# A Mamba block with a gated feed-forward: the last state of the first half of the channels leaves TensorE for VectorE

## The chip, the cores and the metric

The kernel runs on one core of a Trainium2 chip. The metric is device time in microseconds (us) of one execution: 1154.04 us, the median of three runs (1153.87 to 1154.09).

## The reference, cut to what matters

For 2 batches of 1024 tokens with 512 features, the input is layer-normalised, passed through a selective scan block and, beside it, through a gated feed-forward with dequantised weights; the output is `x + scan_block * silu(feed_forward)`. The part at issue is the scan over 16 states for 1024 channels:

```
h_n(t) = exp(dt(t) * A_n) * h_n(t-1) + dt(t) * B_n(t) * x(t)      for each channel and state n
y(t)   = sum over n of C_n(t) * h_n(t)                            for each channel
out    = (y + D * x) * silu(z)                                    then a product with out_proj
```

C_n(t) depends on the token and the state, D on the channel.

## The kernel before, in words

Each batch runs in two halves of four channel blocks (128 channels on the partitions, 1024 tokens along them). In a half, the 16 states follow one another. For each state and each block GpSimd multiplies `dtx` (dt times x) with B's row, which a broadcast load has put into `bn` (`input`, L627); ScalarE writes exp(dt*A) into the PSUM buffer `psA` (`decay`, L732); VectorE scans (`scan`, L1253) into `hb`. With tokens along the partition's row, C_n(t) varies along the row, so the scanned tiles are turned: TensorE transposes them for a token block of 128 at a time into `psT` (`turn`, L991, four transposes for one of eight token blocks), where C_n(t) is one scalar per partition. VectorE multiplies two token blocks by it and adds them into `yT` (`add_y`, L1265 by way of the helper at L1103), ScalarE scales the other six into `yc` (L753), and GpSimd adds these into `yT` with an accumulating DMA (`gather_y`, L637). When a half is over, `turn_back` (L972) transposes `yT` back into `psT`, eight transposes a channel block; VectorE adds D times x to it (`add_skip`), multiplies by silu(z) (`times_z`, L1244), and the next half's first state may be scanned into the tile that held z.

A half is written out as 64 quarters (four a state; `QUARTERS`). In quarter p TensorE turns two token blocks of state p // 4 and then does the matmul steps that `steps_of` gives to this quarter: gate and up projections (L876), z (L1004), the down projection (L1015). VectorE's loop (L1331) scans block p % 4 of the next state in the same quarter, so that the last four quarters, 60 to 63, have no scan: there the last state is turned, and beside it TensorE makes the next half's dt (`dt_proj`, L961), ScalarE its softplus (L726) and VectorE its `dtx` (`drive`, L1217).

In the second half the last state is already handled otherwise (`ROWS = [NS, NS - 1]`): C's row of state 15 is loaded into `bn` (`"C"` in `SP_ORDER`), VectorE multiplies the four scanned tiles by it (L1234) and adds each to D times x (L1236, shown under L1103) in `last_state`; `add_skip` is then a plain addition (L1227). In the first half all 16 states are turned, the last one's eight token blocks all added by VectorE.

SyncE's queue issues the loads in the order of the list `SP_ORDER` and stops at each wait: `("C",)` C's row, `("N", 0)` and `("N", 1)` the rows of B for the next half's first two states, `("d", j, 0)` the stores of the feed-forward's output, `("back",)` the four loads of z into `hb`, `("F", 1)` the next half's second gate weights. The waits behind N are on counts of finished GpSimd products:

```
def load_b(n, t, h=h):
    sp.wait_ge(s_u, unit(b, h, n, 0) + 4)
    if n == 0 and h == 0 and b > 0:
        sp.wait_ge(s_hc, b * DH)
```

VectorE's order at the start of the second half is written out by hand: `add_skip(0)`, `times_z(0)`, `drive(1, 3)`, `add_skip(1)`, `scan(0, 0, 0)`, `times_z(1)`, `add_skip(2)`, `scan(0, 0, 1)`, and so on (L1308 to L1325). GpSimd's products for the first two blocks of the second half wait for `dtx` and B's row alone; from the third on they also wait for a scan to free the buffer `ub`.

Of the kernel before, what the change touches and what calls it, by code (L numbers as in the profile page):

```python
# [34 lines left out]
ALU = mybir.AluOpType  # L35
# [3 lines left out]
P = 128  # L39
# [32 lines left out]
REST = 6  # L72
ROWS = [NS, NS - 1]
TURNED = 127


def steps_of(p, h):
    if h == 0:
        steps, at, n = STEPS[:-REST], p, QUARTERS
    elif p < QUARTERS - 4:  # L80
        steps, at, n = STEPS[:TURNED], p, QUARTERS - 4
    else:
        steps, at, n = STEPS[TURNED:], p - (QUARTERS - 4), 4
    return steps[len(steps) * at // n:len(steps) * (at + 1) // n]


def rows_ahead(b, h):
    return b * sum(ROWS) + sum(ROWS[:h])


def ends(p, h):

    done = []
    for kind, i, s in steps_of(p, h):
        if kind != "d" and s % HK == HK - 1:
            done.append((kind, i, s // HK))
        if kind == "d" and s == IT - 1:
# [11 lines left out]

# [5 lines left out]
YD = TB - YA  # L115
Y_ORDER = [2, 0, 3, 4, 5, 1, 6, 7]


def y_order(n):
    return list(range(TB)) if n == NS - 1 else Y_ORDER  # L120


def y_pos(n, tb):
    return y_order(n).index(tb)


TD_HALF = [(NS - 1) * YD + TB, (NS - 1) * YD]
TC_HALF = (NS - 1) * YA
# [24 lines left out]
def build(nc, x, w_in, chan, w_x, w_dt, ln_w, w_out, gu_q, gu_s, dn_q, dn_s, lr_a, lr_b, out):  # L153
    ctx = ExitStack()
    with ctx:
# [170 lines left out]
        def t_group(b, h, n, tb):  # L326
            return rows_ahead(b, h) * TB + n * TB + tb

        def summed(b, h, n, tb):

            at = n * YD + tb if n < NS - 1 else (NS - 1) * YD + y_pos(n, tb)
            return b * sum(TD_HALF) + sum(TD_HALF[:h]) + at

        def by_dve(n, tb):

            return n == NS - 1 or tb < YD

# [91 lines left out]
        def _(sp):  # L429
# [39 lines left out]
            for b in range(NB):  # L469
# [30 lines left out]
                for h in range(HALVES):  # L500
                    def load_b(n, t, h=h):
                        sp.wait_ge(s_u, unit(b, h, n, 0) + 4)
                        if n == 0 and h == 0 and b > 0:
                            sp.wait_ge(s_hc, b * DH)
                        sp.dma_start(bn[:, t, :], ss_rows[b, bass.ds(n + R, 1), :].to_broadcast([P, L])).then_inc(s_B[t], 16)
# [33 lines left out]
                    for what in SP_ORDER:  # L539
# [8 lines left out]
                        elif what[0] == "C":  # L548
                            if h + 1 == HALVES:
                                sp.wait_ge(s_u, unit(b, h, NS - 1, 0) + 8)  # L550
                                sp.dma_start(bn[:, 0, :], ss_rows[b, E - 1:E, :].to_broadcast([P, L])).then_inc(s_crow, 16)
                        elif what[0] == "g":
# [38 lines left out]
                if b + 1 < NB:  # L591

                    sp.wait_ge(s_tfd, t_group(b, HALVES, 0, 0))
                    sp.wait_ge(s_ym, b * DH + DH)
                    load_small()
                    sp.wait_ge(s_yb, blk(b, HALVES, 0))
                    load_x(b + 1)
                    load_w_in(b + 1, 0)
                    load_w_in(b + 1, 1)
# [63 lines left out]
        def _(act):  # L663
# [16 lines left out]
            for b in range(NB):  # L680
# [40 lines left out]
                for h in range(HALVES):  # L721
# [17 lines left out]
                    def scale_y(n, tb):  # L739

                        act.wait_ge(s_tfd, t_group(b, h, n, y_pos(n, tb)) + 1)
                        if n == 0:
                            if h:
                                act.wait_ge(s_yb, blk(b, h, 0))
                            to = yT[:, tb, :]
                        else:
                            e, a = divmod(tb - YD, YG)
                            if 2 * n + e == 3 and a == 0:
                                act.wait_ge(s_ths[4], th_stored(b, h, 4, -1))
                            if 2 * n + e > 4:  # L750
                                act.wait_ge(s_yacc[1 - e], gathered(b, h, (2 * n + e - 3) // 2))
                            to = yc[:, ring(n, e), a, :]
                        act.activation(to, psT[:, y_pos(n, tb) % 2, :], ACT.Copy,  # L753
                                       scale=ssm[:, tb, R + NS + n:R + NS + n + 1]).then_inc(s_tcp, 1)
# [50 lines left out]
                    for p in range(QUARTERS):  # L805
# [12 lines left out]
                        for tb in Y_ORDER[2 * q:2 * q + 2]:  # L818
                            if n < ROWS[h] and not by_dve(n, tb):
                                scale_y(n, tb)  # L820
# [12 lines left out]
        def _(pe):  # L833
# [54 lines left out]
            for b in range(NB):  # L888
# [61 lines left out]
                for h in range(HALVES + 1):  # L950
# [25 lines left out]
                    def turn(n, t, tb):  # L976

                        at = y_pos(n, tb)
                        if at == 0:
# [3 lines left out]
                        if n > 0 or at > 1:  # L983
                            n0 = n if at > 1 else n - 1
                            tb0 = y_order(n0)[at - 2]
                            if by_dve(n0, tb0):
                                pe.wait_ge(s_tdve, summed(b, h, n0, tb0) + 1)
                            else:
                                pe.wait_ge(s_tcp, copied(b, h, n0, tb0) + 1)
# [59 lines left out]
                    for p in range(QUARTERS):  # L1049
                        n, q = p // 4, p % 4  # L1050
                        if n < ROWS[h]:
                            turn(n, n % 2, y_order(n)[2 * q])
                            turn(n, n % 2, y_order(n)[2 * q + 1])
                        if h + 1 < HALVES and n == NS - 1 and q + 1 < DH:
# [44 lines left out]
        def _(dve):  # L1099
# [68 lines left out]
            for b in range(NB):  # L1168
# [43 lines left out]
                for h in range(HALVES + 1):  # L1212
# [6 lines left out]
                    def add_skip(i):  # L1219

                        k, m = blk(b, h - 1, i), (h - 1) * DH + i
                        dve.wait_ge(s_yb, k + 1)
                        if h < HALVES:
                            stt(xc[:, m, :], xc[:, m, :], cc[:, m, DP:DP + 1], psT_row, ALU.mult, ALU.add).then_inc(s_ybr, 1)
                        else:
                            dve.wait_ge(s_ym, b * DH + i + 1)
                            dve.tensor_tensor(xc[:, m, :], xc[:, m, :], psT_row, ALU.add).then_inc(s_ybr, 1)  # L1227

                    def last_state(i):

                        k, m = b * DH + i, h * DH + i
                        dve.wait_ge(s_crow, 16 * b + 16)
                        dve.wait_ge(s_scan, unit(b, h, NS - 1, i) + 3)
                        dve.tensor_tensor(hb[:, DH + i, :], hb[:, DH + i, :], bn[:, 0, :], ALU.mult).then_inc(s_hc, 1)  # L1234
                        dve.wait_ge(s_hc, k + 1)
# [20 lines left out]
                    def add_y(n, tb):  # L1256

                        at = y_pos(n, tb)
                        dve.wait_ge(s_tfd, t_group(b, h, n, at) + 1)
# [71 lines left out]
                    for p in range(QUARTERS):  # L1331
                        n, q = p // 4, p % 4
                        if n + 1 < NS:
                            scan(n + 1, 1 - n % 2, q)
                        for tb in y_order(n)[2 * q:2 * q + 2]:
                            if n < ROWS[h] and by_dve(n, tb):
                                add_y(n, tb)
                        if n == ROWS[h]:
                            last_state(q)
# [67 lines left out]
```

## Time and profile before

| | |
|---|---|
| median of three runs | 1154.04 us (1153.87 to 1154.09) |
| profiled execution, its own time | 1153.82 us |
| its span in the profile | 1151.7 us |
| TensorE busy | 1103.5 us, 96% |
| VectorE busy | 926.9 us, 80% |
| GpSimd busy | 734.7 us, 64% |
| ScalarE busy | 674.3 us, 59% |
| TensorE's granted clock, mean | 0.992 |

The profiled execution's own time is 2.1 us longer than its span. Shares are means over stages with different limits: the switch of halves happens once a batch, near 300 to 350 us and near 860 to 910 us of the span, and is read from these stretches.

### The profile page before, as it was taken

Reading aid. Unit: us, or ns where it says so; the run is one execution under the profiler, and the core shown is the slowest. Engines: PE = TensorE matmul, PEld = TensorE weight load, DVE = VectorE, ACT = ScalarE, POOL = GpSimd, SP = SyncE. Lnnn points to the kernel's source line nnn. Section 1 sums busy time; section 2 is a strip of 40 time slices with the busy share of each in tenths; the row PEclk is TensorE's granted clock in tenths of the full one; section 3 lists DMA queues with packets and bytes.
Section 4 is the critical chain, followed back from the end, with each engine's and each line's share of the span. In section 5 each row is a group of like instructions: output and inputs, shape, how many; then the busy total and the mean of one; then the engine's idle time right before and its main releaser. Section 6 shows DMA issues by size and latency. Waiting matters only on the chain.

```text
span 1151.7 us, 12396 instructions
## 1 busy us (share of the span) xinstructions
PE 1103.5 (96%) x4366; PEld 589.5 (51%) x4366; DVE 926.9 (80%) x741; ACT 674.3 (59%) x850; POOL 734.7 (64%) x406
## 2 busy tenths in 40 slices
PE   5998999999999999999999899999999999999998
PEld 3443455555545555554443335555555455555543
DVE  4897999999789999996315469999987899999820
ACT  3224577877647777764022357777775477777410
POOL 2000799999537999980410048999983599999311
PEclk9998999999999999999999899999999999999999
DMA  7663289999914999999411124999984289998941
GB/s 248 218 205 128 100 206 235 249 243 225 247 54 118 241 238 261 209 201 315 174 37 36 46 82 130 239 238 250 240 205 149 84 207 247 242 238 193 280 181 43
DMA packets 62162, 215.44 MB, mean 187 GB/s; under 512 B 6762, under 2 KB 6890, under 8 KB 61588
## 3 DMA queue, kind: packets, MB, share of 16 engines
q0 software_dynamic: 16128, 88.09, 38.8%
q1 hardware_dynamic: 44388, 120.88, 30.9%
q10 hardware_dynamic: 1584, 5.68, 1.2%
q8 instruction: 35, 0.57, 0.2%
q14 instruction: 27, 0.22, 0.1%
HBM read 103.56 MB, written 22.98 MB: 110 GB/s over the span
## 4 chain that ended last, share of the span: by engine, by line
POOL 39%; PE 28%; issue 19%; DVE 11%; ACT 2%; DMA 1%; POOLq 0%; DVEq 0%; SPq 0%
POOL ub L627 34%; PE psM L1076 8%; PE psM L1015 6%; DVE hb L1253 5%; POOL yT L637 5%; PE psA L845 4%; PE psM L876 3%; PE psT L991 2%; DVE xc L1244 1%; DVE th L1103 1%; PE psA L961 1%; DMA yT<-yc 1%; DVE xc L1103 1%; DVE hid L1103 1%; PE psT L840 1%
## 5 line engine op out<-in xcount | busy, mean ns | idle before, releaser
L627 POOL TENSOR_TENSOR ub<-dtx,bn 128x1024 f32<-128x1024 f32 x256 | 647.0, 2590 | 275.0 <-DMA bn<-ss_rows_scratch 187.3
L1253 DVE TENSOR_TENSOR_SCAN hb<-psA,ub 128x1024 f32<-128x1024 f32 x256 | 581.7, 2280 | 26.4 <-POOL ub L627 23.2
L732 ACT ACTIVATE psA<-dt,cc 128x1024 f32<-128x1024 f32 x256 | 285.9, 1119 | 139.9 <-DVE hb L1253 138.0
L876 PE MATMUL psM<-xnT,w_ts 128*126 128x512 f32 x704 | 328.8, 598 | 3.5 <-DVE th L1103 3.5
L991 PEld LDWEIGHTS psT<-ident,hb 128*128 128x128 f32 x1984 | 226.9, 141 | 166.0 <-issue 82.5
L991 PE MATMUL psT<-ident,hb 128*128 128x128 f32 x1984 | 270.9, 275 | 13.1 <-DVE yT L1103 7.3
L753 ACT ACTIVATE yc<-psT,ssm 128x512 f32<-128x512 f32 x336 | 216.9, 679 | 20.9 <-PE psT L991 13.2
L876 PEld LDWEIGHTS psM<-xnT,w_ts 128*126 128x126 f32 x704 | 122.8, 190 | 114.8 <-issue 114.8
L1015 PE MATMUL psM<-w_dn,hid 126*128 126x512 f32 x352 | 163.3, 594 | 0.0
L1004 PE MATMUL psM<-xnT,w_ts 128*128 128x512 f32 x256 | 121.4, 593 | 0.0
L637 POOL DMA_DIRECT2D yT<-yc x112 | 111.2, 993 | 8.6 <-ACT yc L753 5.2
L845 PE MATMUL psA<-xnT,w_ts 128*128 128x512 f32 x256 | 114.7, 599 | 0.0
L1076 PE MATMUL psM<-dt,xc 128*128 128x512 f32 x256 | 111.7, 592 | 0.0
L1103 DVE SCALAR_TENSOR_TENSOR yT<-psT,ssm,yT 128x512 f32<-128x512 f32 x128 | 92.4, 727 | 14.0 <-PE psT L991 14.0
L1103 DVE SCALAR_TENSOR_TENSOR hb<-psA,cc,hb 128x1023 f32<-128x1023 f32 (+2 forms) x48 | 61.5, 1281 | 49.4 <-ACT hb L689 48.2
L655 POOL TENSOR_TENSOR hid<-hid,dtx 128x512 f32<-128x512 f32 x16 | 20.1, 1265 | 115.4 <-DMA hid<-x_dram 66.6
L1015 PEld LDWEIGHTS psM<-w_dn,hid 126*128 126x128 f32 x352 | 61.4, 190 | 56.4 <-issue 56.4
L845 PEld LDWEIGHTS psA<-xnT,w_ts 128*128 128x128 f32 x256 | 47.1, 190 | 61.1 <-issue 60.3
L1076 PEld LDWEIGHTS psM<-dt,xc 128*128 128x128 f32 x256 | 47.8, 190 | 56.0 <-issue 55.5
L1353 DVE TENSOR_TENSOR dtx<-psM,dtx 128x512 f32<-128x512 f32 x16 | 11.1, 692 | 80.0 <-PE psM L1076 80.0
L1004 PEld LDWEIGHTS psM<-xnT,w_ts 128*128 128x128 f32 x256 | 43.8, 190 | 31.6 <-issue 31.6
L697 ACT ACTIVATE xc<-hb 128x1024 f32<-128x1024 f32 x16 | 16.9, 1057 | 68.9 <-DVE hb L1103 68.9
(85 smaller groups left out, 576.6 us busy)
## 6 DMA issues: line engine op xcount, KB each, us to landing
yT<-yc POOLq DMA_DIRECT2D x112, 768.0 KB, 8.4
bn<-ss_rows_scratch SPq DMA_DIRECT2D x66, 512.0 KB, 7.1
w_ts<-w_gu_scratch SPq DMA_DIRECT2D x44, 504.0 KB, 5.3
w_ts<-w_in_dram SPq DMA_DIRECT2D x32, 256.0 KB, 5.1
hb<-z_scratch SPq DMA_DIRECT2D x16, 512.0 KB, 7.3
z_scratch<-hid SPq DMA_DIRECT2D x28, 256.0 KB, 6.7
w_gu_scratch<-hid ACTq DMA_DIRECT2D x11, 504.0 KB, 5.1
yT<-x_dram SPq DMA_DIRECT2D x8, 512.0 KB, 8.9
```

The lines of the kernel that those rows point to most:

```text
L627: pool.tensor_tensor(ub[:, i % 2, :], dtx[:, i, :], bn[:, t, :], ALU.mult).then_inc(s_u, 1)
L637: pool.dma_start(yT[:, YD + e * YG:YD + e * YG + YG, :].rearrange("p a c -> p (a c)"), yc[:, ring(n, e), :, :].rearrange("p a c -> p (a c) ...
L732: act.activation(psA[:, i % 2, :], dt[:, i, :], ACT.Exp, scale=negA[:, h * DH + i, bass.ds(n, 1)]).then_inc(s_a, 1)
L753: act.activation(to, psT[:, y_pos(n, tb) % 2, :], ACT.Copy, scale=ssm[:, tb, R + NS + n:R + NS + n + 1]).then_inc(s_tcp, 1)
L845: mm = pe.matmul(psA[:, dst, c * 512:(c + 1) * 512], w_is[:, t, k, :], xnT[:, k, c * 512:(c + 1) * 512], start=(k == 0), stop=(k == HK - 1))
L876: mm = pe.matmul(psM[0:IM, gu, :], w_ts[:, off % 2, at:at + IM], xnT[:, k, h * CH:(h + 1) * CH], start=(k == 0), stop=(k == HK - 1))
L991: mm = pe.transpose(psT[:, at % 2, i * P:(i + 1) * P], hb[:, t * DH + i, tb * P:(tb + 1) * P], ident[:, :])
L1004: mm = pe.matmul(psM[:, c, :], w_is[:, off % 2, k, :], xnT[:, k, c * 512:(c + 1) * 512], start=(k == 0), stop=(k == HK - 1))
L1015: mm = pe.matmul(psM[:, j % 2, :], hid[0:IM, k, j * P:(j + 1) * P], w_dn[0:IM, k, :], start=(k == 0), stop=(k == IT - 1))
L1076: mm = pe.matmul(psM[:, tb % 2, :], xc[:, k, tb * P:(tb + 1) * P], w_o[:, k, :], start=(k == 0), stop=(k == DB - 1))
L1103: return dve.scalar_tensor_tensor(out=out, in0=in0, scalar=scalar, in1=in1, op0=op0, op1=op1)
L1253: dve.tensor_tensor_scan(hb[:, t * DH + i, :], psA[:, i % 2, :], ub[:, i % 2, :], 0.0, ALU.mult, ALU.add).then_inc(s_scan, 1)
```

## The change

The first half now ends as the second does. State 15 isn't turned in either half (`ROWS = NS - 1`). The load of C's row is made in both halves. At quarter 60 VectorE multiplies all four scanned tiles by C's row (`times_c`), and in each of the quarters 60 to 63 it adds one of them to D times x (`last_state`). `add_skip` is a plain addition in both halves. B's row for the next half's first state goes into the same buffer as C's row, so its load now waits until all four multiplications are done (`s_hc`), and it has moved behind the second store of the feed-forward's output in SyncE's order. The first half's matmul steps are now spread as 125 over 60 quarters and 9 over the last four; before, 134 over 64.

```diff
-ROWS = [NS, NS - 1]
-TURNED = 127
+ROWS = NS - 1
+TURNED = [125, 127]
...
 def steps_of(p, h):
-    if h == 0:
-        steps, at, n = STEPS[:-REST], p, QUARTERS
-    elif p < QUARTERS - 4:
-        steps, at, n = STEPS[:TURNED], p, QUARTERS - 4
+    steps = STEPS if h else STEPS[:-REST]
+    if p < QUARTERS - 4:
+        steps, at, n = steps[:TURNED[h]], p, QUARTERS - 4
     else:
-        steps, at, n = STEPS[TURNED:], p - (QUARTERS - 4), 4
+        steps, at, n = steps[TURNED[h]:], p - (QUARTERS - 4), 4
     return steps[len(steps) * at // n:len(steps) * (at + 1) // n]
...
-            ("z", 3, 0), ("F", 0), ("B", 13), ("z", 3, 1), ("w",), ("B", 14), ("B", 15), ("d", 0, 0), ("C",), ("N", 0),
-            ("d", 1, 0), ("W",), ("back",), ("F", 1), ("g", 0), ("d", 2, 0), ("N", 1), ("d", 3, 0), ("g", 1), ("g", 2)]
+            ("z", 3, 0), ("F", 0), ("B", 13), ("z", 3, 1), ("w",), ("B", 14), ("B", 15), ("d", 0, 0), ("C",),
+            ("d", 1, 0), ("N", 0), ("W",), ("back",), ("F", 1), ("g", 0), ("d", 2, 0), ("N", 1), ("d", 3, 0), ("g", 1), ("g", 2)]
...
-                        if n == 0 and h == 0 and b > 0:
-                            sp.wait_ge(s_hc, b * DH)
+                        if n == 0 and b + h > 0:
+                            sp.wait_ge(s_hc, blk(b, h, 0))
...
                         elif what[0] == "C":
-                            if h + 1 == HALVES:
-                                sp.wait_ge(s_u, unit(b, h, NS - 1, 0) + 8)
-                                sp.dma_start(bn[:, 0, :], ss_rows[b, E - 1:E, :].to_broadcast([P, L])).then_inc(s_crow, 16)
+                            sp.wait_ge(s_u, unit(b, h, NS - 1, 0) + 8)
+                            sp.dma_start(bn[:, 0, :], ss_rows[b, E - 1:E, :].to_broadcast([P, L])).then_inc(s_crow, 16)
...
                         dve.wait_ge(s_yb, k + 1)
-                        if h < HALVES:
-                            stt(xc[:, m, :], xc[:, m, :], cc[:, m, DP:DP + 1], psT_row, ALU.mult, ALU.add).then_inc(s_ybr, 1)
-                        else:
-                            dve.wait_ge(s_ym, b * DH + i + 1)
-                            dve.tensor_tensor(xc[:, m, :], xc[:, m, :], psT_row, ALU.add).then_inc(s_ybr, 1)
-
-                    def last_state(i):
-
-                        k, m = b * DH + i, h * DH + i
-                        dve.wait_ge(s_crow, 16 * b + 16)
+                        dve.wait_ge(s_ym, k + 1)
+                        dve.tensor_tensor(xc[:, m, :], xc[:, m, :], psT_row, ALU.add).then_inc(s_ybr, 1)
+
+                    def times_c(i):
+
+                        dve.wait_ge(s_crow, 16 * (b * HALVES + h) + 16)
                         dve.wait_ge(s_scan, unit(b, h, NS - 1, i) + 3)
                         dve.tensor_tensor(hb[:, DH + i, :], hb[:, DH + i, :], bn[:, 0, :], ALU.mult).then_inc(s_hc, 1)
+
+                    def last_state(i):
+
+                        k, m = blk(b, h, i), h * DH + i
                         dve.wait_ge(s_hc, k + 1)
                         stt(xc[:, m, :], xc[:, m, :], cc[:, m, DP:DP + 1], hb[:, DH + i, :], ALU.mult,
                             ALU.add).then_inc(s_ym, 1)
...
-                        for tb in y_order(n)[2 * q:2 * q + 2]:
-                            if n < ROWS[h] and by_dve(n, tb):
+                        for tb in Y_ORDER[2 * q:2 * q + 2]:
+                            if n < ROWS and by_dve(tb):
                                 add_y(n, tb)
-                        if n == ROWS[h]:
+                        if p == QUARTERS - 4:
+                            for i in range(DH):
+                                times_c(i)
+                        if n == ROWS:
                             last_state(q)
```

## Rows read from the trace of the kernel before

**Rows 1.** Chain of waits across the first switch (start us, us, what).
```profile
301.49 1.06 PE psA L961 x4
302.54 1.03 PE psT L991 x8
303.57 1.06 PE psA L961 x4
304.62 1.91 PE psM L1015 x4
306.54 0.88 PE psT L991 x8
...
315.11 2.58 PE psM L1015 x6
317.69 0.89 PE psT L972 x8
318.60 1.29 DVE xc L1103
```

**Rows 2.** VectorE's timeline, first switch (start us, us, engine, line, operation).
```profile
298.97 2.28 DVE L1253 TENSOR_TENSOR_SCAN hb<-psA,ub 128x1024 f32<-128x1024 f32 x1
...
316.04 1.22 DVE L1217 TENSOR_TENSOR dtx<-dt,xc 128x1024 f32<-128x1024 f32 x1
318.60 1.28 DVE L1103 SCALAR_TENSOR_TENSOR xc<-xc,cc,psT 128x1024 f32<-128x1024 f32 x1 [1.35 <-PE psT L972]
319.99 1.22 DVE L1244 TENSOR_TENSOR xc<-xc,hb 128x1024 f32<-128x1024 f32 x1
321.13 1.22 DVE L1217 TENSOR_TENSOR dtx<-dt,xc 128x1024 f32<-128x1024 f32 x1
322.26 1.27 DVE L1103 SCALAR_TENSOR_TENSOR xc<-xc,cc,psT 128x1024 f32<-128x1024 f32 x1
323.46 2.28 DVE L1253 TENSOR_TENSOR_SCAN hb<-psA,ub 128x1024 f32<-128x1024 f32 x1
325.66 1.20 DVE L1244 TENSOR_TENSOR xc<-xc,hb 128x1024 f32<-128x1024 f32 x1
...
335.85 3.07 DVE L1244 TENSOR_TENSOR xc<-xc,hb 128x1024 f32<-128x1024 f32 x1
```

**Rows 3.** Second switch: one row of the chain, one of VectorE's timeline.
```profile
877.00 0.89 PE psT L972 x8
...
882.77 2.28 DVE L1253 TENSOR_TENSOR_SCAN hb<-psA,ub 128x1024 f32<-128x1024 f32 x1
```

**Rows 4.** VectorE's timeline at the end of the second half, first batch.
```profile
513.89 2.28 DVE L1253 TENSOR_TENSOR_SCAN hb<-psA,ub 128x1024 f32<-128x1024 f32 x1
516.08 1.20 DVE L1234 TENSOR_TENSOR hb<-hb,bn 128x1024 f32<-128x1024 f32 x1
517.32 1.29 DVE L1103 SCALAR_TENSOR_TENSOR xc<-xc,cc,hb 128x1024 f32<-128x1024 f32 x1
518.52 1.22 DVE L1234 TENSOR_TENSOR hb<-hb,bn 128x1024 f32<-128x1024 f32 x1
...
529.33 1.22 DVE L1227 TENSOR_TENSOR xc<-xc,psT 128x1024 f32<-128x1024 f32 x1 [3.37 <-PE psT L972]
531.46 1.23 DVE L1244 TENSOR_TENSOR xc<-xc,hb 128x1024 f32<-128x1024 f32 x1 [0.91 <-ACT hb L779]
```

**Rows 5.** ScalarE's timeline: softplus and silu(z) at the first switch, silu(z) later.
```profile
312.37 1.11 ACT L726 ACTIVATE dt<-psA,cc 128x1024 f32<-128x1024 f32 x1 [1.34 <-PE psA L961]
...
318.26 3.90 ACT L779 ACTIVATE hb<-hb 128x1024 f32<-128x1024 f32 x4
...
530.36 3.90 ACT L779 ACTIVATE hb<-hb 128x1024 f32<-128x1024 f32 x4
```

**Rows 6.** Timeline: SyncE's issues at the first switch, GpSimd's last DMA issue.
```profile
287.27 0.32 SPq L505 DMA_DIRECT2D bn<-ss_rows_scratch  x1
300.99 0.86 POOL L637 DMA_DIRECT2D yT<-yc  x1 [1.83 <-ACT yc L753]
304.56 4.02 SPq L569 DMA_DIRECT2D hb<-z_scratch  x4
```

**Rows 7.** DMA to landing: all loads into bn, all of z.
```profile
DMA to landing us min/median/max: 3.7/7.1/10.3
...
DMA to landing us min/median/max: 5.7/7.3/9.3
```

**Rows 8.** DMA issues in narrow windows at 287, 304.5 and 301 us (median us to landing).
```profile
bn<-ss_rows_scratch SPq DMA_DIRECT2D x1, 512.0 KB, 4.7
...
hb<-z_scratch SPq DMA_DIRECT2D x1, 512.0 KB, 6.3
...
yT<-yc POOLq DMA_DIRECT2D x1, 768.0 KB, 8.4
```

**Rows 9.** GpSimd's timeline, first switch.
```profile
309.69 2.35 POOL L627 TENSOR_TENSOR ub<-dtx,bn 128x1024 f32<-128x1024 f32 x1 [7.84 <-issue]
...
325.88 3.19 POOL L627 TENSOR_TENSOR ub<-dtx,bn 128x1024 f32<-128x1024 f32 x1 [10.04 <-DVE hb L1253]
...
335.49 2.35 POOL L627 TENSOR_TENSOR ub<-dtx,bn 128x1024 f32<-128x1024 f32 x1 [1.91 <-DVE hb L1253]
```

**Rows 10.** Timeline near 16 us: GpSimd waits behind two VectorE instructions; its usual length at 562 us.
```profile
15.79 1.62 DVE L1103 SCALAR_TENSOR_TENSOR hid<-ub,dt 128x504 f32<-128x504 int32 x2 [0.89 <-DMA ub<-gu_q_dram]
...
16.27 1.70 POOL L618 TENSOR_SCALAR yT<-yT,rs,nm 128x512 f32<-128x512 f32 x1
...
561.98 0.76 POOL L618 TENSOR_SCALAR yT<-yT,rs,nm 128x512 f32<-128x512 f32 x1
```

**Rows 11.** TensorE's timeline: the last `turn_back` of the first switch.
```profile
328.19 1.06 PE L972 MATMUL psT<-ident,yT 128*128 128x128 f32 x8 [1.00 <-DVE xc L1103]
329.09 12.18 PE L876 MATMUL psM<-xnT,w_ts 128*126 128x512 f32 x28
```

**Rows 12.** Busy time in 4 us windows (PE, PEld, DVE, ACT, POOL, granted clock, DMA share, GB/s).
```profile
316.00:320.00 4.00, 4.00 (x16) 2.16 (x15) 2.55 (x4) 3.97 (x4) 0.00 (x0) 1.00 0.36 143
...
324.00:328.00 4.00, 3.19 (x14) 1.58 (x12) 4.00 (x4) 3.00 (x3) 2.12 (x1) 1.00 0.17 66
```

More of the change, by code:

```diff
@@ L72 @@
 REST = 6
-ROWS = [NS, NS - 1]
-TURNED = 127
+ROWS = NS - 1
+TURNED = [125, 127]
 def steps_of(p, h):
-    if h == 0:
-        steps, at, n = STEPS[:-REST], p, QUARTERS
-    elif p < QUARTERS - 4:
-        steps, at, n = STEPS[:TURNED], p, QUARTERS - 4
+    steps = STEPS if h else STEPS[:-REST]
+    if p < QUARTERS - 4:
+        steps, at, n = steps[:TURNED[h]], p, QUARTERS - 4
     else:
-        steps, at, n = STEPS[TURNED:], p - (QUARTERS - 4), 4
+        steps, at, n = steps[TURNED[h]:], p - (QUARTERS - 4), 4
     return steps[len(steps) * at // n:len(steps) * (at + 1) // n]
-def rows_ahead(b, h):
-    return b * sum(ROWS) + sum(ROWS[:h])
 def ends(p, h):
@@ L116 @@
 Y_ORDER = [2, 0, 3, 4, 5, 1, 6, 7]
[L119 to L127, printed above, removed]
+TD_HALF = ROWS * YD
 TC_HALF = (NS - 1) * YA
@@ L326, in t_group, with by_dve @@
         def t_group(b, h, n, tb):
-            return rows_ahead(b, h) * TB + n * TB + tb
+            return (b * HALVES + h) * ROWS * TB + n * TB + tb
         def summed(b, h, n, tb):
[L331 to L336, printed above, removed]
+            return (b * HALVES + h) * TD_HALF + n * YD + tb
+        def by_dve(tb):
+            return tb < YD
         def ring(n, e):
@@ L593, in _ @@
                     sp.wait_ge(s_tfd, t_group(b, HALVES, 0, 0))
-                    sp.wait_ge(s_ym, b * DH + DH)
+                    sp.wait_ge(s_ym, blk(b, HALVES, 0))
                     load_small()
@@ L739, in scale_y @@
                     def scale_y(n, tb):
-                        act.wait_ge(s_tfd, t_group(b, h, n, y_pos(n, tb)) + 1)
+                        act.wait_ge(s_tfd, t_group(b, h, n, Y_ORDER.index(tb)) + 1)
                         if n == 0:
@@ L752, in scale_y @@
                             to = yc[:, ring(n, e), a, :]
-                        act.activation(to, psT[:, y_pos(n, tb) % 2, :], ACT.Copy,
+                        act.activation(to, psT[:, Y_ORDER.index(tb) % 2, :], ACT.Copy,
                                        scale=ssm[:, tb, R + NS + n:R + NS + n + 1]).then_inc(s_tcp, 1)
@@ L818, in _ @@
                         for tb in Y_ORDER[2 * q:2 * q + 2]:
-                            if n < ROWS[h] and not by_dve(n, tb):
+                            if n < ROWS and not by_dve(tb):
                                 scale_y(n, tb)
@@ L976, in turn @@
                     def turn(n, t, tb):
-                        at = y_pos(n, tb)
+                        at = Y_ORDER.index(tb)
                         if at == 0:
@@ L984, in turn @@
                             n0 = n if at > 1 else n - 1
-                            tb0 = y_order(n0)[at - 2]
-                            if by_dve(n0, tb0):
+                            tb0 = Y_ORDER[at - 2]
+                            if by_dve(tb0):
                                 pe.wait_ge(s_tdve, summed(b, h, n0, tb0) + 1)
@@ L1050, in _ @@
                         n, q = p // 4, p % 4
-                        if n < ROWS[h]:
-                            turn(n, n % 2, y_order(n)[2 * q])
-                            turn(n, n % 2, y_order(n)[2 * q + 1])
+                        if n < ROWS:
+                            turn(n, n % 2, Y_ORDER[2 * q])
+                            turn(n, n % 2, Y_ORDER[2 * q + 1])
                         if h + 1 < HALVES and n == NS - 1 and q + 1 < DH:
@@ L1256, in add_y @@
                     def add_y(n, tb):
-                        at = y_pos(n, tb)
+                        at = Y_ORDER.index(tb)
                         dve.wait_ge(s_tfd, t_group(b, h, n, at) + 1)
```

## The prediction

> **What bounds the kernel now.** I read the chain of waits first, at the switch of halves, then each engine's timeline there. In the chain the reader is to see that from 301.5 to 317.7 us every piece is TensorE's: dt projections, turns of state 15, down-projection steps, without a gap, up to the first `turn_back` [rows 1]. VectorE waits for that one: its first `add_skip` starts at 318.60, 1.35 us idle before it [rows 2]. From there the chain is VectorE's: `add_skip`, `times_z`, `drive`, `add_skip`, and the second half's first scan at 323.46 [rows 2]. So the switch ends first on TensorE, then on VectorE's hand-written order. The second batch repeats it: `turn_back` to that scan is 5.77 us in both [rows 1 to 3]. About 0.2% (2.3 us) is what a measurement of this kernel can tell from no change.
>
> **TensorE.** Eight turns a switch go, 32 transposes, four groups of eight: 1.03 + 3 x 0.88 = 3.67 us [rows 1], the third and fourth group being 0.88 like the second. The dt projections and steps between stay. `turn_back(0)` moves from 317.69 to 314.02 and ends at 314.91. It also needs the last gather, issued at 300.99 and 8.4 us to landing [rows 6, 8], so 309.4: 4.6 us of slack. The other spread of steps moves no total: 125 are done by quarter 60 both ways, and a step is at most one quarter late. I cost it at nothing; without cover it is one step, 0.86 us.
>
> **VectorE.** The eight additions of state 15 go; four multiplications and four additions over 1024 tokens come. The second half shows the prices: 1.22 and 1.28 us, the first 2.19 us after the last scan's start [rows 4]. Back to back, multiplications start 1.14 us apart (319.99 to 321.13) and additions 1.20 (517.32 to 518.52) [rows 2, 4]. From 298.97 + 2.19 = 301.16: four at 1.14, four at 1.20 and three `drive` at 1.14 put `drive(1, 2)` at 312.8 to 314.0, where it ended at 317.26 before [rows 2]. TensorE's 314.91 covers all of it, by 0.9 us; without this cover the excess would be paid one to one. `add_skip` as a plain addition is 1.22 for 1.28 [rows 2, 4]. In the second half only the order of the eight instructions changes, and VectorE idles 3.37 us behind them [rows 4]: nothing.
>
> **SyncE's queue.** C's row takes the place that B's row had (287.27, the same wait on GpSimd), lands 4.7 us later [rows 6, 8] and is wanted at 301.2: hidden. B's row now waits for the fourth multiplication, 301.16 + 3 x 1.14 + 1.22 = 305.8, 18.5 us later than before. Everything behind it waits too. The z loads go from 304.56 to about 306.3; the gate weights, the third output store and B's second row follow z as before, and are wanted later. The nearest load in time, the first of z, took 6.3 us beside the gather [rows 8]; bounds for rows of B are 3.7 and 10.3 [rows 7]. I take 6.3: B lands at 312.1 (309.5 to 316.1), z from 312.6 on (5.7 to 9.3 us: 312.0 to 315.6). One more 512 KB a switch fits, since the DMA share falls to 0.36 by 316 to 320 [rows 12].
>
> **ScalarE.** Three groups of turns lie ahead of the last dt projection: 1.03 + 2 x 0.88 = 2.79 us. Its softplus goes from 312.37 to 309.58, the first silu(z) from 318.26 to 315.47 [rows 5], at which z has landed. `times_z(0)` starts 1.10 us after that (530.36 to 531.46) [rows 4, 5]: 316.57. `add_skip(0)`, 314.95 to 316.15, is done by then: 0.4 us of the gain waits for ScalarE.
>
> **GpSimd against VectorE.** This is where I choose. At 335.85 `times_z(3)` took 3.07 us instead of 1.22: GpSimd had begun a product at 335.49 and VectorE's two-operand SBUF multiplication finished 1.08 us after its end [rows 2, 9]. The other way round, the product of 325.88, behind a `times_z` begun at 325.66, took 3.19 instead of 2.35, so it ran from 0.14 us before that one's end [rows 2, 9]. Near 16 us GpSimd's 0.76 us instruction took 1.70: it waited through the first of two VectorE instructions on SBUF operands and then through the second as well [rows 10]. So VectorE, back to back, stays ahead of a waiting GpSimd. Before, the second half's first two products ran from 309.69 beside additions from PSUM. Now `times_c`, `last_state` and `drive` stand without a gap, all on two SBUF operands, until 314.0. The first product, ready at 312.1, starts at 313.85 and ends at 316.2; the second follows at once, to 318.5. `times_z(0)`, ready at 316.57, is held to 318.5 and ends at 319.58. Then `drive(1, 3)` at 319.5, `add_skip(1)` at 320.64, the scan at 321.78 against 323.46: 1.68 us gained of TensorE's 3.67. The two later `add_skip` add 0.06 each before the last `turn_back`, which waits for VectorE [rows 11]; the gate steps behind it follow. I take 1.75 us a switch.
>
> The Trainium skill's page SBUF — State Buffer, section Who interferes with whom, says of this pair that the one which issues first holds it for its whole instruction. If that means that a waiting GpSimd is served before VectorE's next instruction, the case is the second rival below; [rows 10] speak against it.
>
> **Sum.** 2 x 1.75 = 3.5 us off the profiled execution's 1153.82 gives 1150.3; the median of the runs stands 0.22 above that execution, so 1150.5 us.
>
> **Rivals.**
> 1. **Nothing in the way of `times_z(0)`.** If B's row takes 8.4 to 10.3 us to land, the first product still runs when `times_z(0)` is ready. VectorE then waits only for that product's end and keeps ahead of the second through `drive(1, 3)`. With landing at 8.5 us the product ends at 316.65, `times_z(0)` 1.08 later, and the scan starts at 319.95: 3.5 us a switch, 7.0 in all, 1147.0. For it: half of the row loads take over 7.1 us [rows 7]. Against: the loads nearest in place took 4.7 and 6.3 [rows 8].
> 2. **GpSimd gets in between.** If B's row lands early (4.7 us, 310.5) and GpSimd is served at VectorE's next change of instruction, both products hold VectorE in full: 311.5 to 313.85 before `last_state(3)`, 315.0 to 317.3 before `drive(1, 2)`. `add_skip(0)` then starts at 318.3, the scan at 323.1: 0.4 us a switch, 0.8 in all, 1153.2. For it: the held `times_z(3)` [rows 2, 9]. Against: [rows 10]. With landing at 6.3 us only one product gets in ahead of `drive(1, 2)`, and the result is again near 1.7.
> 3. **B's row comes too late (slower).** GpSimd's first product needs it, and now nothing hides its load. The scan can start 2.35 us after landing; it is as late as before when the row lands at 323.46 - 2.35 = 321.1, that is 15.2 us after issue. Beyond that each microsecond costs one a switch: at 17 us, 2 x 1.8 = 3.6, so 1157.6. For it: the load meets the gather and four z loads of 512 KB, a mix that no row shows. Against: no load of `bn` took over 10.3 [rows 7].
> 4. That the change doesn't do what it says (TensorE's time refilled by something else): a wait of `turn_back(1)` or the next for VectorE appears, but TensorE has idled there before, at a granted clock of 1.00, the 2.4 GHz level [rows 11, 12]. I give it no chance of its own.
>
> **How the numbers follow.** The forecast gets 0.50, the first rival 0.18, the second 0.20, the third 0.12. The first two are faster by more than 2.3 us: 0.68. The second rival is within 0.2%: 0.20. The third is slower: 0.12. The range goes from all of TensorE's 3.67 us a switch (1154.04 - 7.4 = 1146.6), to no gain at all, 1153.9: it takes in the forecast, whose own span is 1.2 to 2.2 us a switch (1149.6 to 1151.6), and both rivals on the fast side; what is left out is the third, 0.12.
>
> **What would show each step.** No L991 beside the dt projections, `turn_back(0)` 3.7 us earlier after the last state-15 scan: the TensorE term. `drive(1, 2)` ending 15 us after the start of the last scan: VectorE's term. The bn load issued right after the fourth L1234-like multiplication and landing 6 us later: the queue. GpSimd's first product starting as the last `drive` ends, and one `times_z` of about 3 us right behind: the forecast; all `times_z` but the known one at 1.22: the first rival; a long `last_state` or `drive`: the second; GpSimd idle on the bn load up to the first scan: the third. The forecast is wrong if `turn_back(0)` doesn't come earlier, or if what is gained by the first scan of the second half isn't there any more at the first turn.

## The result and the profile after

The changed kernel takes 1150.69 us, median of 19 runs (1148.12 to 1153.07), against 1153.58 us for the kernel before (19 runs, 1152.07 to 1155.68): ratio 0.9972, interval 0.9965 to 0.9980, so 2.3 to 4.0 us less. (The ratio is worked out over all the runs; the two medians alone give 0.9975.) 1150.5 was forecast.

Where it came from is seen when both profiled spans are cut at four scans of VectorE: the first half's last scan and the second half's first one, in each batch.

| stretch | before, us | after, us |
|---|---|---|
| start to the last scan of the first half | 298.97 | 299.45 |
| to the first scan of the second half (first switch) | 24.49 | 22.81 |
| to the last scan of the next batch's first half | 534.82 | 534.27 |
| to the first scan of its second half (second switch) | 24.49 | 22.82 |
| to the end of the span | 268.93 | 268.35 |

The two switches give 1.68 and 1.67 us. The other three stretches come to 0.65 us less together, in a kernel whose runs before the change spread over 3.6 us. Below, times within a switch are counted from the start of that last scan, and called "at 12.7".

VectorE's timeline at the first switch after the change, against [rows 2] (`add_skip` is now L1209, `times_z` L1229, `drive` L1202, the scan L1238, the multiplication by C L1215):

```profile
299.45 2.28 DVE L1238 TENSOR_TENSOR_SCAN hb<-psA,ub 128x1024 f32<-128x1024 f32 x1
301.65 4.61 DVE L1215 TENSOR_TENSOR hb<-hb,bn 128x1024 f32<-128x1024 f32 x4
...
312.03 1.28 DVE L1088 SCALAR_TENSOR_TENSOR xc<-xc,cc,hb 128x1024 f32<-128x1024 f32 x1
313.23 1.22 DVE L1202 TENSOR_TENSOR dtx<-dt,xc 128x1024 f32<-128x1024 f32 x1
316.09 1.22 DVE L1209 TENSOR_TENSOR xc<-xc,psT 128x1024 f32<-128x1024 f32 x1 [1.64 <-PE psT L957]
317.72 2.35 DVE L1229 TENSOR_TENSOR xc<-xc,hb 128x1024 f32<-128x1024 f32 x1 [0.41 <-ACT hb L764]
320.00 1.21 DVE L1202 TENSOR_TENSOR dtx<-dt,xc 128x1024 f32<-128x1024 f32 x1
...
322.26 2.28 DVE L1238 TENSOR_TENSOR_SCAN hb<-psA,ub 128x1024 f32<-128x1024 f32 x1
```

The four multiplications begin 2.20 us after the last scan's start; `drive(1, 2)` ends at 15.0, and VectorE waits 1.64 us for TensorE and 0.41 for ScalarE. `times_z(0)` takes 2.35 us where the others take 1.2. GpSimd's timeline in the same stretch, its first product alone and then the two together, and its third:

```profile
312.11 4.55 POOL L612 TENSOR_TENSOR ub<-dtx,bn 128x1024 f32<-128x1024 f32 x1 [9.78 <-DMA bn<-ss_rows_scratch]
...
312.11 6.88 POOL L612 TENSOR_TENSOR ub<-dtx,bn 128x1024 f32<-128x1024 f32 x2 [9.78 <-DMA bn<-ss_rows_scratch]
324.68 3.19 POOL L612 TENSOR_TENSOR ub<-dtx,bn 128x1024 f32<-128x1024 f32 x1 [5.69 <-DVE hb L1238]
```

The first product waited for B's row until 312.11 and was then held: 4.55 us instead of 2.35. If the work itself took the usual 2.35, it began 2.2 us later, at 314.31, which is 0.14 us before `drive(1, 2)` ends at 314.45. The second follows and ends at 318.99; `times_z(0)`, ready at 317.72, ends 1.08 us after that. SyncE's issues and the landing of B's row, against [rows 6 to 8]:

```profile
287.76 0.32 SPq L536 DMA_DIRECT2D bn<-ss_rows_scratch  x1
306.33 0.32 SPq L491 DMA_DIRECT2D bn<-ss_rows_scratch  x1
306.84 2.71 SPq L554 DMA_DIRECT2D hb<-z_scratch  x4
...
bn<-ss_rows_scratch SPq DMA_DIRECT2D x1, 512.0 KB, 5.7
```

ScalarE's timeline: its first silu(z) (L764) starts right behind the load of its function table (`ACT_TABLE_LOAD`), at 17.18, and `times_z(0)` 1.09 us after it:

```profile
315.34 1.28 ACT L764 ACT_TABLE_LOAD   x1
316.63 3.90 ACT L764 ACTIVATE hb<-hb 128x1024 f32<-128x1024 f32 x4
```

TensorE's timeline of the kernel before has its first `turn_back` at 317.52 (in the chain of [rows 1] it is put at 317.69); the row above it is of quarter 59:

```profile
299.60 1.88 PE L1015 MATMUL psM<-w_dn,hid 126*128 126x512 f32 x4
...
317.52 1.04 PE L972 MATMUL psT<-ident,yT 128*128 128x128 f32 x8
```

TensorE's timeline after; before, the stretch from the first dt projection (L946, formerly L961) held four groups of L991:

```profile
300.08 2.74 PE L1000 MATMUL psM<-w_dn,hid 126*128 126x512 f32 x6
302.76 1.99 PE L946 MATMUL psA<-w_ts 32*128 32x512 f32 x8
...
310.62 4.56 PE L1000 MATMUL psM<-w_dn,hid 126*128 126x512 f32 x10
315.01 1.04 PE L957 MATMUL psT<-ident,yT 128*128 128x128 f32 x8
...
326.93 1.06 PE L957 MATMUL psT<-ident,yT 128*128 128x128 f32 x8 [1.67 <-DVE xc L1209]
```

The turns are gone, and `turn_back(0)` (L957) comes at 15.56 instead of 18.55. Quarter 59 holds three down-projection steps (x6: two records each) where it held two (x4).

### The profile page after: what moved, and what is told of

Read it like the earlier page. It is cut to its first block, busy times and chain, and to the rows that moved or that the text cites. A ratio compares the mean times of both kernels' runs of the same rounds, so it can differ in the third digit from the quotient of the medians.

```text
span 1147.7 us, 12270 instructions
## 1 busy us (share of the span) xinstructions
PE 1097.2 (96%) x4302; PEld 582.8 (51%) x4302; DVE 934.7 (81%) x741; ACT 673.5 (59%) x850; POOL 738.2 (64%) x406
## 4 chain that ended last, share of the span: by engine, by line
POOL 42%; issue 28%; PE 16%; DVE 9%; DMA 2%; ACT 2%; POOLq 0%; DVEq 0%; SPq 0%; ACTq 0%
POOL ub L612 36%; PE psM L1061 8%; POOL yT L622 5%; DVE hb L1238 5%; PE psM L1000 4%; PE psM L861 2%; DMA yT<-yc 2%; DVE xc L1229 1%; DVE th L1088 1%; PE psA L946 1%; DVE xc L1209 1%; PE psT L976 1%; ACT L764 0%; DMA yT<-x_dram 0%; DVE st L1095 0%
## 5 line engine op out<-in xcount | busy, mean ns | idle before, releaser
L1238 DVE TENSOR_TENSOR_SCAN hb<-psA,ub 128x1024 f32<-128x1024 f32 x256 | 581.7, 2280 | 26.2 <-POOL ub L612 22.6
L976 PEld LDWEIGHTS psT<-ident,hb 128*128 128x128 f32 x1920 | 219.9, 141 | 162.0 <-issue 75.2
L976 PE MATMUL psT<-ident,hb 128*128 128x128 f32 x1920 | 263.8, 276 | 13.3 <-DVE yT L1088 7.8
L1088 DVE SCALAR_TENSOR_TENSOR yT<-psT,ssm,yT 128x512 f32<-128x512 f32 x112 | 81.2, 725 | 0.0
```

The lines of the kernel that those rows point to most:

```text
L976: mm = pe.transpose(psT[:, at % 2, i * P:(i + 1) * P], hb[:, t * DH + i, tb * P:(tb + 1) * P], ident[:, :])
L1088: return dve.scalar_tensor_tensor(out=out, in0=in0, scalar=scalar, in1=in1, op0=op0, op1=op1)
L1238: dve.tensor_tensor_scan(hb[:, t * DH + i, :], psA[:, i % 2, :], ub[:, i % 2, :], 0.0, ALU.mult, ALU.add).then_inc(s_scan, 1)
```

## The experiments

The theory: TensorE's 3.67 us are won at `turn_back(0)`, and some 2 us of them are lost again because GpSimd's first two products now collide with VectorE's instructions on two SBUF operands. The rivals: another cause for the long `times_z(0)`, TensorE not the limit, the spread of the steps, or the late row of B itself.

| kernel | first scan, us after the last (first, second switch) | median, us | ratio to before | interval |
|---|---|---|---|---|
| before | 24.49, 24.49 | | | |
| changed | 22.81, 22.82 | 1150.69 | 0.9972 | 0.9965 to 0.9980 |
| e1, second product held back | 21.73, 21.67 | 1147.51 | 0.9940 | 0.9928 to 0.9953 |
| e2, steps as before | 23.91, 23.91 | 1151.60 | 0.9977 | 0.9969 to 0.9986 |
| e3, both | 20.82, 20.81 | 1147.45 | 0.9939 | 0.9927 to 0.9952 |
| e4, 32 transposes back on TensorE | 25.22, 25.22 | 1154.70 | 1.0004 | 0.9995 to 1.0013 |
| e5, B's row behind the z loads | 25.59, 24.92 | 1153.99 | 0.9999 | 0.9990 to 1.0008 |
| e6, B's row behind the third store | 23.85, 23.84 | 1151.14 | 0.9970 | 0.9960 to 0.9980 |
| e7, first product held back | 23.09, 23.10 | 1150.51 | 0.9958 | 0.9945 to 0.9972 |
| e8, both products held back, steps as before | 20.82, 20.81 | 1146.44 | 0.9930 | 0.9917 to 0.9942 |
| e9, `drive(1, 2)` ahead of `last_state(3)` | 22.61, 22.60 | 1148.93 | 0.9953 | 0.9936 to 0.9970 |

The scan's distance is from one profiled execution each; the ratios are from repeated runs against the kernel before on the same chip.

**e1, the second product waits for VectorE's last `drive`.**

```diff
-pool.wait_ge(s_dtx, blk(b, h, i) + 1)
+pool.wait_ge(s_dtx, blk(b, h, DH if h and i == 1 else i + 1))
```

> The changed kernel, but at the switch GpSimd's second product also waits for VectorE's last drive of the switch. Theory (GpSimd's second product holds times_z(0)): times_z(0) takes 1.22 us instead of 2.35, the second half's first scan starts 21.7 us after the last scan of the first half instead of 22.8, some 1.1 us a switch, 2.3 us less in all than the changed kernel. Rival (times_z(0) is long for another cause, its operands for instance): it stays at 2.35 and the time stays.

VectorE's timeline, first and second switch, and GpSimd's first product in each:

```profile
311.07 3.37 DVE L1088 SCALAR_TENSOR_TENSOR xc<-xc,cc,hb 128x1024 f32<-128x1024 f32 x1
...
316.81 1.23 DVE L1229 TENSOR_TENSOR xc<-xc,hb 128x1024 f32<-128x1024 f32 x1
...
873.23 1.23 DVE L1229 TENSOR_TENSOR xc<-xc,hb 128x1024 f32<-128x1024 f32 x1 [0.41 <-ACT hb L764]
...
310.71 2.65 POOL L612 TENSOR_TENSOR ub<-dtx,bn 128x1024 f32<-128x1024 f32 x1 [9.34 <-DMA bn<-ss_rows_scratch]
...
867.69 4.49 POOL L612 TENSOR_TENSOR ub<-dtx,bn 128x1024 f32<-128x1024 f32 x1 [10.04 <-DMA bn<-ss_rows_scratch]
```

`times_z(0)` takes 1.23 us in both, and the scans come at 21.7 as expected: the second product was what held it, not its operands. The ratios put the gain over the changed kernel at 0.0032, 3.7 us, where 2.3 were expected; the two intervals leave room for both. The first switch shows a case that was not expected. There the row landed at 12.22, GpSimd waited 0.3 us only, and `last_state(3)`, due at 12.58, was held and took 3.37 us instead of 1.28. Here that costs the scan 0.06 us only (21.73 against 21.67), since VectorE would have waited for TensorE afterwards. But the prediction's rule that VectorE, back to back, stays ahead of a waiting GpSimd does not hold.

**e2, the first half's steps spread as before, and e3, both edits.**

```diff
-    if p < QUARTERS - 4:
+    if h == 0:
+        at, n = p, QUARTERS
+    elif p < QUARTERS - 4:
```

> The changed kernel, but with the first half's matmul steps spread as in the kernel before (134 over 64 quarters). Theory: turn_back(0) and ScalarE's silu come 0.86 us earlier in the switch, but times_z(0) is still held until GpSimd's second product ends, so the first scan stays 22.8 us behind the last and the time stays within 0.5 us of the changed kernel. Rival (the spread costs a step in full): 0.86 us a switch, 1.7 us less in all.

> Both of the edits above. Theory: with the product out of the way TensorE and ScalarE set the time of times_z(0), so the steps' 0.86 us now counts: first scan 20.8 us behind the last scan, 2.0 us a switch, 4.0 us less in all than the changed kernel. Rival of the first run: no more than 1.7 us less.

The timelines of e2's first switch (VectorE, GpSimd's first product alone, TensorE's first `turn_back`), then those of e3's (VectorE, GpSimd):

```profile
311.44 3.38 DVE L1090 SCALAR_TENSOR_TENSOR xc<-xc,cc,hb 128x1024 f32<-128x1024 f32 x1
314.75 3.38 DVE L1204 TENSOR_TENSOR dtx<-dt,xc 128x1024 f32<-128x1024 f32 x1
...
311.14 2.60 POOL L614 TENSOR_TENSOR ub<-dtx,bn 128x1024 f32<-128x1024 f32 x1 [9.40 <-DMA bn<-ss_rows_scratch]
...
313.56 1.04 PE L959 MATMUL psT<-ident,yT 128*128 128x128 f32 x8
```

```profile
314.17 1.22 DVE L1211 TENSOR_TENSOR xc<-xc,psT 128x1024 f32<-128x1024 f32 x1 [0.78 <-PE psT L959]
315.80 1.23 DVE L1231 TENSOR_TENSOR xc<-xc,hb 128x1024 f32<-128x1024 f32 x1 [0.41 <-ACT hb L766]
...
311.27 4.33 POOL L614 TENSOR_TENSOR ub<-dtx,bn 128x1024 f32<-128x1024 f32 x1 [9.61 <-DMA bn<-ss_rows_scratch]
```

e2 missed: not 22.8 but 23.9 in both switches. The row landed at 12.28 and 12.42, before `last_state(3)` starts at 12.58; the first product got in ahead of `last_state(3)` and the second ahead of `drive(1, 2)`. This is the prediction's second rival, at 0.58 us gained a switch. The steps don't move the row: it is issued at 6.88 and 6.87 here as in the changed kernel. So e2 alone doesn't test its own theory; `turn_back(0)`, at 14.70 instead of 15.56, does come 0.86 us earlier as expected. In e3, with the same steps, the row landed at 12.88 and 12.63, and the scan is at 20.8 as expected: with the products out of the way, the step that had moved into quarter 59 is worth 0.86 us (21.67 to 20.81 in the second switch). In the time this cannot be told: 0.9939 and 0.9940.

**e4, 32 transposes back on TensorE**, of the normalised input instead of state 15, into `psT`; nobody reads them.

```diff
+elif h == 0:
+    for at in range(2 * q, 2 * q + 2):
...
+        for i in range(DH):
+            pe.transpose(psT[:, at % 2, i * P:(i + 1) * P], xnT[:, i, at * P:(at + 1) * P], ident[:, :])
```

> The changed kernel, but TensorE still makes 32 transposes of the same shape in the last four quarters of the first half, of another tile, and nobody reads them. Theory (TensorE sets the start of the switch): turn_back(0) comes 3.67 us later, times_z(0) is no longer held, the first scan starts 25.0 us behind the last, 2.2 us a switch, 4.4 us more in all than the changed kernel and about 1.5 us more than before. Rival (VectorE or GpSimd sets it): within 1 us of the changed kernel.

```profile
319.39 1.22 DVE L1218 TENSOR_TENSOR xc<-xc,psT 128x1024 f32<-128x1024 f32 x1 [5.50 <-PE psT L957]
320.71 1.22 DVE L1238 TENSOR_TENSOR xc<-xc,hb 128x1024 f32<-128x1024 f32 x1
...
318.31 1.04 PE L957 MATMUL psT<-ident,yT 128*128 128x128 f32 x8
```

The rows are VectorE's and TensorE's. `turn_back(0)` is at 19.41, 3.85 us later than in the changed kernel, where 3.67 were expected. `add_skip(0)` waits 5.50 us for it, `times_z(0)` is not held, and the scan is at 25.22: 2.4 us a switch more than the changed kernel. The ratio is 0.0032 above it, 3.7 us where 4.4 were expected. With the 32 transposes kept, nothing of the gain is left: the scan is 0.73 us later than before, and in the time e4 can't be told from the kernel before.

**e5 and e6, B's row issued later.**

```diff
-("d", 1, 0), ("N", 0), ("W",), ("back",), ("F", 1), ("g", 0), ("d", 2, 0), ("N", 1)
+("d", 1, 0), ("W",), ("back",), ("N", 0), ("F", 1), ("g", 0), ("d", 2, 0), ("N", 1)
...
+("d", 1, 0), ("W",), ("back",), ("F", 1), ("g", 0), ("d", 2, 0), ("N", 0), ("N", 1)
```

The second line is e5's, the third e6's.

> The changed kernel, but B's row for the next half is issued behind the four z loads instead of before them, so that it lands some 2.8 us later, about 15.3 to 16.2 us after the last scan's start instead of 12.7. Theory (what counts is whether GpSimd's first product is still running when times_z(0) is ready, 18.27): landing after 15.9, times_z(0) waits only for the first product's end, the second comes behind drive(1, 3), and the first scan starts 21.7 to 22.0 us behind the last, earlier than with the earlier row; landing before 15.9, the second product gets in and the scan is at 23.2 to 23.9. Rival (a late row costs what it is late): 2.8 us later, 25.6. No long last_state or drive in either.

> The changed kernel, but B's row is issued behind the z loads, the gate weights and the third store, some 5.3 us later: it lands 18 to 18.7 us after the last scan's start, when VectorE is about to start times_z(0). Theory: GpSimd's first product then runs behind times_z(0) and drive(1, 3), from 20.5 to 22.9, and the scan waits for it: 22.9 to 23.2, no slower than the changed kernel by more than 1 us in all; if it gets in between times_z(0) and drive(1, 3), 24.0. Rival (one for one): 28.

VectorE's and GpSimd's timelines, e5's first switch, then e6's:

```profile
316.59 2.98 DVE L1229 TENSOR_TENSOR xc<-xc,hb 128x1024 f32<-128x1024 f32 x1 [0.41 <-ACT hb L764]
319.49 3.36 DVE L1202 TENSOR_TENSOR dtx<-dt,xc 128x1024 f32<-128x1024 f32 x1
...
316.13 2.36 POOL L612 TENSOR_TENSOR ub<-dtx,bn 128x1024 f32<-128x1024 f32 x1 [14.93 <-DMA bn<-ss_rows_scratch]
```

```profile
317.12 1.23 DVE L1229 TENSOR_TENSOR xc<-xc,hb 128x1024 f32<-128x1024 f32 x1 [0.41 <-ACT hb L764]
318.26 3.39 DVE L1202 TENSOR_TENSOR dtx<-dt,xc 128x1024 f32<-128x1024 f32 x1
...
318.16 2.41 POOL L612 TENSOR_TENSOR ub<-dtx,bn 128x1024 f32<-128x1024 f32 x1 [16.03 <-DMA bn<-ss_rows_scratch]
```

Both expectations missed in part. Behind the z loads the row was issued at 9.57 and 9.10 and took 8.2 and 8.0 us, not 5.7: it landed at 17.81 and 17.12, not at 15.3 to 16.2. `times_z(0)` then waited for the first product's end as the theory says, but the second product got in ahead of `drive(1, 3)`, 3.36 us instead of 1.22: the scan is at 25.6 and 24.9. The first is the rival's figure by chance: it stood for a row 2.8 us late, and this one is 5.2 us late, which one for one would give 28.0. In e6, with the row still later (19.31, 18.54), only `drive(1, 3)` is held, by the first product, and the scan is at 23.85, 0.15 below the expectation's second case. So a later row is not paid one for one: e6's, the later one, gives the earlier scan, and what it costs depends on which VectorE instructions the two products meet.

**e7 and e8, the first product held back too.**

```diff
-pool.wait_ge(s_dtx, blk(b, h, i) + 1)
+pool.wait_ge(s_dtx, blk(b, h, 3 if h and i == 0 else i + 1))
...
+pool.wait_ge(s_dtx, blk(b, h, i + 3 if h and i < 2 else i + 1))
```

The second line is e7's; e8 has the third and the steps of e2.

> The changed kernel, but GpSimd's first product of the second half also waits for drive(1, 2), so that it cannot get in ahead of VectorE's last_state(3) or drive(1, 2) when B's row lands early. Theory: no long last_state or drive in any switch; the first product starts 15.1 us after the last scan, the second follows and holds times_z(0), scan at 23.0 in both switches; the time is that of the changed kernel's profiled execution or up to 0.5 us more, and below the kernel with the earlier steps. Rival (it was not the order of the row and VectorE's instructions): the long last_state stays in some switch.

> The changed kernel with the steps as before, the first product held until drive(1, 2) and the second until drive(1, 3). Theory: neither product can hold VectorE; scan at 20.8 us in both switches, whatever the landing of B's row; 4.0 us less in all than the changed kernel's profiled execution, and as fast as the kernel with both edits or up to 0.9 us faster (where the row lands early). Rival: the two early switches do not happen there, no difference.

VectorE and GpSimd in e7's first switch (the first product alone), then in e8's:

```profile
317.30 2.64 DVE L1229 TENSOR_TENSOR xc<-xc,hb 128x1024 f32<-128x1024 f32 x1 [0.41 <-ACT hb L764]
...
314.17 2.36 POOL L612 TENSOR_TENSOR ub<-dtx,bn 128x1024 f32<-128x1024 f32 x1 [12.25 <-issue]
```

```profile
312.08 1.28 DVE L1090 SCALAR_TENSOR_TENSOR xc<-xc,cc,hb 128x1024 f32<-128x1024 f32 x1
316.92 1.23 DVE L1231 TENSOR_TENSOR xc<-xc,hb 128x1024 f32<-128x1024 f32 x1 [0.41 <-ACT hb L766]
320.33 2.28 DVE L1240 TENSOR_TENSOR_SCAN hb<-psA,ub 128x1024 f32<-128x1024 f32 x1
...
314.64 2.36 POOL L614 TENSOR_TENSOR ub<-dtx,bn 128x1024 f32<-128x1024 f32 x1 [12.25 <-issue]
319.36 2.37 POOL L614 TENSOR_TENSOR ub<-dtx,bn 128x1024 f32<-128x1024 f32 x1 [2.35 <-DVE dtx L1204]
```

The scans came as expected: 23.1 in both switches of e7, where `times_z(0)` alone is held (2.64 us), 20.8 in both of e8, no instruction held in e8. e8 has the lowest median here, 1146.44 us, 0.9930 of the kernel before; its interval overlaps e3's, so that the first product's wait adds anything in the time is not shown.

**e9, `drive(1, 2)` ahead of `last_state(3)`**, to see when a waiting GpSimd gets in.

```diff
+if h + 1 < HALVES and p == QUARTERS - 1:
+    drive(h + 1, q - 1)
 if n == ROWS:
     last_state(q)
...
-if h + 1 < HALVES and n == NS - 1 and q > 0:
+if h + 1 < HALVES and n == NS - 1 and 0 < q < 3:
```

> The changed kernel, but in quarter 63 of the first half drive(1, 2) (a tensor_tensor) comes before last_state(3) (a scalar_tensor_tensor). B's row is expected some 12.2 to 13.0 us after the last scan's start, when drive(1, 2) is about to start or running (12.6 to 13.8). Theory A (a waiting GpSimd gets in behind a VectorE tensor_tensor and not behind a scalar_tensor_tensor): last_state(3) is held, 3.4 us instead of 1.28, in both switches, GpSimd's first product waits less than 1.3 us. Theory B (only a product that asks before VectorE's instruction has started gets in behind it): where the row lands after 12.6, last_state(3) takes 1.28 and the first product waits until 14.9.

VectorE in the first switch, then VectorE and GpSimd in the second:

```profile
311.91 3.38 DVE L1088 SCALAR_TENSOR_TENSOR xc<-xc,cc,hb 128x1024 f32<-128x1024 f32 x1
...
867.71 1.22 DVE L1202 TENSOR_TENSOR dtx<-dt,xc 128x1024 f32<-128x1024 f32 x1
868.85 3.38 DVE L1088 SCALAR_TENSOR_TENSOR xc<-xc,cc,hb 128x1024 f32<-128x1024 f32 x1
...
867.43 3.71 POOL L612 TENSOR_TENSOR ub<-dtx,bn 128x1024 f32<-128x1024 f32 x1 [9.62 <-DMA bn<-ss_rows_scratch]
```

`last_state(3)` is held in both switches, in the first with the row landed at 12.68, which is theory A and not B. But in the second the product had asked at 12.30, while `drive(1, 1)` ran, and `drive(1, 2)` still went ahead of it; it waited 1.36 us. So neither theory stands as a rule.

## Why the prediction was right, point by point

- **TensorE's 3.67 us.** Right in cause (e4) and nearly in size: with the same steps as before, `turn_back(0)` comes at 14.70 in e2 against 18.55, so the turns were worth 3.85 us. But in the changed kernel it came only 2.99 us earlier. The step that failed is "the other spread of steps", costed at nothing: it moved one step into quarter 59, between the last scan and the dt projections, and that took back the 0.86 us that the prediction names as its bound. In the changed kernel GpSimd's second product hides it; with that out of the way it shows in the scan (21.67 in e1's second switch, 20.81 in e3's). From 20.81, where neither loss is left, to the changed kernel's 22.82, the 2.01 us are 0.86 for the step and 1.15 for the held `times_z(0)`; the prediction put nearly all of its 2.0 down to GpSimd.
- **VectorE.** `drive(1, 2)` at 13.78 to 15.0, as worked out. Its cover of 0.9 us was 1.64, TensorE being later than forecast.
- **SyncE's queue.** C's row hidden; B's row issued at 6.9 as forecast and landed in 5.7 us for 6.3; z in time for ScalarE, whose first silu(z) follows its table load without a wait.
- **ScalarE.** The first silu(z) at 17.18 and `times_z(0)` ready at 18.27 are both 0.7 us later than forecast, behind TensorE; the hold until 19.5 hides this too.
- **GpSimd against VectorE.** The held `times_z(0)` ends at 20.62; the prediction's 319.58 is 20.61. The scan is at 22.81, forecast 22.81. That end hangs on `drive(1, 2)` and two products of 2.35 us, all forecast rightly, and not on TensorE's term, so the hundredths don't bear that term out. The reason for the first product's wait was too general: "VectorE, back to back, stays ahead of a waiting GpSimd" was read from one row near 16 us [rows 10]. It held in both switches of the changed kernel's profile and failed in e1's first, both of e2's, and in e5, e6 and e9. That the row landed in the stretch where it holds was luck: of the 12 profiled switches of the changed kernel, e1 to e4 and e9, where the row is issued at 6.9, it landed after 12.58, the start of `last_state(3)` in the changed kernel, in 8 and before it in 4. In the changed kernel's profile it was 0.08 and 0.23 us after.
- **The rule about the ports.** SBUF — State Buffer, section Who interferes with whom, in the Trainium skill, says that whichever of the two issues first has the ports that VectorE and GpSimd share for its whole instruction, and the other waits. The held `times_z(0)` (2.35 us) and `last_state(3)` (3.37 us) agree. But a product that asked before a VectorE instruction was due did not always go first: of two that both wait, here either was served first.
- **Rivals.** The first (a later row helps) fell in e5, where the first product still ran when `times_z(0)` was ready: the second got in ahead of `drive(1, 3)`. It falls at the rival's own landing, 15.3, too: e7's first product ran from 15.13, the second followed and held `times_z(0)`, and the scan is at 23.1. The second rival (the products get in between) is real, and came in e2. The third had its break-even wrong: it was put at a landing at 22.1, but e5's row at 17.1 and 17.8 is already past the scan of before, by way of the held instructions; e6's later row is not.
- **The sum.** 2 x 1.75 = 3.5 us was forecast; the switches gave 3.35 in the profile and the median 2.9. At the first switch's last `turn_back` the gain is 1.74 us (328.19 before [rows 11], 326.93 after, each from its last scan), as taken. By its own terms the prediction's 1.68 and 2 x 0.06 would be 1.80, and its third rival's break-even 15.3 us after issue, not 15.2; neither matters. e2's row landed 0.30 and 0.16 us before `last_state(3)` was due, and its scan is 1.1 us later than the changed kernel's. That the changed kernel's spread of 5 us over its runs comes from such landings would fit, and so would the ratios of e6 and e7, whose first product can't come early: 0.9970 and 0.9958 against 0.9972, although their scans are 1.0 and 0.3 us later. It was not measured, and the intervals overlap.

## What to carry to other kernels

When work moves from TensorE to VectorE, look at what GpSimd does beside it, not at VectorE's own sum alone: here VectorE instructions with two SBUF operands stood where ones that read PSUM had run beside GpSimd's products without a hold [rows 9], and the held `times_z(0)` alone gave back 1.15 us a switch of the 2.82 that e1 shows. A semaphore that keeps GpSimd's slack work behind the instruction on the path costs one wait and won these 1.15 us back, against 1.7 a switch for the change itself. Work moved to another quarter can cost as well: the spread of steps was not part of the idea and cost 0.86 us where nothing hid it. And when a load is moved behind a wait, its landing decides not only when its consumer may start but what the consumer runs into.

## What was not expected of the hardware

Between two VectorE instructions on two SBUF operands, back to back, a waiting GpSimd product was sometimes served and sometimes not, and always the same way at the same place in the order of instructions. Ahead of `last_state(3)` (a scalar_tensor_tensor, behind a `drive`) it was served in 5 of 5 cases (e1, e2, e9). Ahead of `drive(1, 2)` behind a `last_state(3)` that had run freely, it was passed over in 7 of 7 (changed kernel, e1, e3, e4); behind one that had itself been held, served in 2 of 2 (e2). Ahead of `drive(1, 3)` behind `times_z(0)`, served in 4 of 4 (e5, e6); between two `drive`, passed over once (e9). What decides is open.
